# A selective-scan stage: the last unit's product with C moved into the silu step, z's matmuls first there, two spreads moved ahead

## What was changed

Three things. Unit 7 of a tile (`held`) gets its product with C on VectorE one step later, behind the first scan of the next step (the silu step, `q % UNITS == 0`), and its sums on TensorE one step later. The matmuls of z stand first in TensorE's silu step, where they stood behind the broadcast of C and the sums. Rows B3 and C1 are spread in step -2, ahead of the second half of delta, where they were in step -1. VectorE's own product of the silu step stays behind the third scan.

```diff
-    "b0": -4, "b1": -3, "b2": -2, "b3": -1, "c1": -1, "c3": 1,
+    "b0": -4, "b1": -3, "b2": -2, "b3": -2, "c1": -2, "c3": 1,
...
+def held(q):
+
+    return q % UNITS == UNITS - 1
+
+
 def due(q):
 
-    return q + 2 if on_pool(q) else q + 1
+    return q + 2 if on_pool(q) or held(q) else q + 1
...
             for w in steps():
+                t = tile_at(w, "silu")
+                if t is not None:
+                    for n, h in enumerate((1, 0)):
+                        pe.wait_ge(S["u_ready"], HALVES * t + n + 1)
+                        mm(mid_ps[h][:, :], w_z[:, C * h:C * (h + 1)], xn[:, D_CONV - 1:]).then_inc(S["z_ready"], 1)
                 q = unit(w)
                 if q is not None and not on_pool(q):
                     bcast_c(q)
...
                         convolved(t, h)
-                t = tile_at(w, "silu")
-                if t is not None:
-                    for n, h in enumerate((1, 0)):
-                        pe.wait_ge(S["u_ready"], HALVES * t + n + 1)
-                        mm(mid_ps[h][:, :], w_z[:, C * h:C * (h + 1)], xn[:, D_CONV - 1:]).then_inc(S["z_ready"], 1)
...
+                q = unit(w - 1)
+                if q is not None and held(q) and d == 0:
+                    read_out(q)
                 q = unit(w)
-                if q is not None and not on_pool(q) and d == (2 if tile_at(w, "silu") is not None else 3):
+                if q is not None and not on_pool(q) and not held(q) and d == (2 if q % UNITS == 0 else 3):
                     read_out(q)
```

## What the kernel has to compute

```python
xn = layer_norm(x)                                   # [L, 128], L = 16384
xin, z = split(xn @ W_in.T)                          # 256 channels each
u = silu(causal_conv(xin, conv_w) + conv_b)          # 4 taps
dt, B, C = split(u @ W_xproj.T)                      # 8, 16, 16 columns
delta = softplus(dt @ W_dt.T + b_dt)
# for each of 256 channels and 16 states, along L:
h = exp(delta * A) * h + (delta * u) * B
y = sum over states of h * C
out = ((y + u * D) * silu(z)) @ W_out.T
```

## Baseline

| | before |
|---|---|
| time, median of 3 runs | 2600.96 us (2559.95 to 2628.76) |
| the profiled execution, its own time | 2532.22 us |
| its span on the slowest core | 2530.4 us |
| VectorE busy | 2263.9 us (89%) |
| GpSimd busy | 2114.2 us (84%) |
| TensorE busy (matmul) | 1849.8 us (73%) |
| ScalarE busy | 1394.8 us (55%) |
| granted TensorE clock, cores | 0.864 to 0.873 |
| one tile, 920.0 to 971.6 us: VectorE, GpSimd, ScalarE busy | 48.90, 48.82, 34.76 us |
| scans (L1165), 1024 | 1261 ns each, idle ahead of them 103.9 us in all |
| matmuls of z (w_z), 600 to 1424 us | mean 618 ns, two for each half |

### One profiled run, no edit

One profiled execution on the slowest core, in us unless ns is written; L12 is line 12 of the kernel. 1 busy time (PEld: TensorE's weight loads), 2 busy tenths in 40 slices (PEclk: granted clock), 3 DMA queues, 4 the chain that ended last, 5 costly groups with the idle time before them and its releaser, 6 DMA issues.

```text
span 2530.4 us, 23899 instructions; the slowest of 8 cores (2522.5 to 2530.4 us)
## 1 busy us (share of the span) xinstructions
PE 1849.8 (73%) x6962; PEld 829.8 (33%) x6962; DVE 2263.9 (89%) x2298; ACT 1394.8 (55%) x2307; POOL 2114.2 (84%) x684
## 2 busy tenths in 40 slices
PE   1667677767677767667777767776578999788788
PEld 0222222222222222222222222222134554688577
DVE  3489999999999999999999999999969999799688
ACT  0556666666666666666666666666422222444522
POOL 1499999999999999999999999999949999665056
PEclk9778888888888888888888888888789999899889
DMA  5566777666777656677656777666510000000101
GB/s 156 92 96 118 107 120 106 95 95 110 112 114 112 99 92 103 119 107 119 101 92 97 118 106 123 103 95 95 96 47 1 1 0 1 1 1 1 34 22 47
DMA packets 123251, 205.75 MB, mean 81 GB/s; under 512 B 23792, under 2 KB 28912, under 8 KB 121968
## 3 DMA queue, kind: packets, MB, share of 16 engines
q1 hardware_dynamic: 120288, 202.72, 48.9%
q10 hardware_dynamic: 2832, 1.49, 0.3%
HBM read 13.29 MB, written 4.19 MB: 7 GB/s over the span
## 4 chain that ended last, share of the span: by engine, by line
POOL 28%; PE 27%; issue 16%; DVE 12%; DMA 7%; ACT 5%; SPq 5%; ACTq 1%; POOLq 0%; DVEq 0%
PE bank L420 27%; POOL arena L1001 10%; POOL arena L1011 6%; DMA arena<-arena 6%; POOL over L1020 5%; SPq L361 4%; DVE v_part L1299 3%; POOL arena L992 3%; POOL over L1023 3%; DVE arena L1165 2%; ACT bank L728 2%; ACT L751 2%; POOL over L1026 1%; DVE arena L1309 1%; DVE stats L1070 1%
## 5 line engine op out<-in xcount | busy, mean ns | idle before, releaser
L1165 DVE TENSOR_TENSOR_SCAN arena<-bank,state,arena 128x512 f32<-128x512 f32 x1024 | 1225.8, 1261 | 103.9 <-issue 46.5
L1001 POOL TENSOR_TENSOR arena<-arena 128x2048 f32<-128x2048 f32 x256 | 1155.5, 4538 | 41.7 <-DMA arena<-arena 41.7
L728 ACT ACTIVATE bank<-arena,a_neg 128x512 f32<-128x512 f32 x1024 | 700.2, 688 | 538.0 <-DVE arena L1165 532.8
L420 PE MATMUL bank<-arena,w_c 128*128 128x512 f32 x704 | 404.3, 710 | 179.0 <-DVE arena L1181 177.1
L1011 POOL TENSOR_TENSOR arena<-arena 128x2048 f32<-128x2048 f32 x96 | 433.5, 4516 | 62.5 <-ACT state L717 62.5
L420 PE MATMUL bank<-arena,sum_sel 128*32 128x512 f32 x2048 | 303.1, 680 | 218.1 <-DVE arena L1173 214.9
L1173 DVE TENSOR_TENSOR arena<-arena,bank 128x2048 f32<-128x2048 f32 x160 | 361.5, 2259 | 1.6 <-PE bank L420 1.6
L420 PEld LDWEIGHTS bank<-arena,w_c 128*128 128x128 f32 x704 | 157.8, 230 | 381.5 <-DVE arena L1181 205.1
L420 PE MATMUL bank<-v_part,w_hl 128*128 128x256 f32 x1728 | 229.9, 294 | 36.5 <-DVE v_part L1299 34.0
L420 PEld LDWEIGHTS bank<-v_part,w_hl 128*128 128x128 f32 x1728 | 220.3, 200 | 52.2 <-DVE v_part L1299 41.9
L420 PE MATMUL bank<-arena,c_sel 128*128 128x512 f32 x320 | 196.6, 701 | 19.5 <-DVE arena L1173 19.4
(11 more groups left out here) (148 smaller groups left out, 2338.2 us busy)
## 6 DMA issues: line engine op xcount, KB each, us to landing
arena<-arena SPq DMA_DIRECT2D x512, 256.0 KB, 4.7
arena<-arena SPq DMA_DIRECT2D x768, 64.0 KB, 4.0
xres<-in_x SPq DMA_DIRECT2D x8, 1024.0 KB, 12.2
out<-arena SPq DMA_DIRECT2D x16, 256.0 KB, 2.0
arena<-over SPq DMA_DIRECT2D x32, 64.0 KB
arena<-in_w SPq DMA_DIRECT2D x2, 576.0 KB, 4.6
arena<-in_t_rot SPq DMA_DIRECT2D x1, 1024.0 KB, 6.5
arena<-in_conv_rows ACTq DMA_DIRECT2D x1, 512.0 KB
```

The costliest lines, as they stand in the source:

```text
L420: return pe.matmul(dst, lhs, rhs, start=start, stop=stop)
L728: act.activation(da_ps[i % DA_BANKS][:, :], delta_rep[h][:, d, :], ACT.Exp, scale=a_neg[:, QUADS * k + d:QUADS * k + d + 1]).then_inc(S["d ...
L1001: pool.tensor_tensor(chain[q % X_BUFS], du_rep[h], b_sb[g].unsqueeze(1).broadcast_to([C, QUADS, T]), ALU.mult).then_inc(S["drive_ready"], 1)
L1165: dve.tensor_tensor_scan(x, da_ps[i % DA_BANKS][:, :], x, state[:, QUADS * k + d:QUADS * k + d + 1], ALU.mult, ALU.add).then_inc(S["scan_r ...
```

## On the chip

New time over old: 0.987, so faster.

The kernel after took 2499.72 us (median of 6 runs, 2499.25 to 2505.20). The ratio to the kernel before is 0.987, with a 95% interval of 0.984 to 0.990: about 33 us less. The profiled execution of after took 2499.57 us with a span of 2497.8 us, against 2532.22 and 2530.4 us.

A forecast was written before the change was run, and what follows sets the result against it. It took a loop between GpSimd and VectorE, through the silu step's wait for ScalarE's decay, to bound the kernel. From a 2601 us median it counted 0.7 us a tile, 22 us over 32 tiles, and predicted 2576 us, between 2525 and 2608.

The forecast's parts named there:

- the silu step's wait: VectorE's 1.20 us wait for ScalarE's decay in the silu step, claimed to lie on the loop that sets the tile's period.
- A gain of 0.7 us a tile, 22 us: In the silu step, a wait of 0.5 us replaces one of 1.20; 0.7 us gained per tile, 22 us over 32 tiles.
- new wait: VectorE's wait for the broadcast of C behind z: ready at 933.2, wanted at 932.74, so 0.5 us.
- the held product is only moved: The held unit's 2.26 us product on VectorE goes into the silu step; claimed to be the same work, only moved.
- the earlier spreads count for nothing: They end GpSimd's 0.80 us wait for a row of B, but it then waits for the save anyway; nothing counted.
- The way to the other side: At TensorE's lower clock z and C take twice as long, the product waits over 3 us; 1 us more a tile, about 2635 us.
- The length of a tile: 32 tiles of about 51.6 us each, with VectorE and GpSimd both busy for nearly 49 of them.
- The level: Whole kernel: 2576 us predicted, between 2525 and 2608, from a 2601 us median of widely spread runs.

## Looking back

### Why the prediction was right about the change and wrong about the level

**Main cause.** The kernel gained because TensorE, which runs its matmuls in the order written, starts z's matmuls 1.2 us sooner in every tile. ScalarE cannot load its exp table and make the next decays until silu(z) is done, VectorE's last scan of the step waits for such a decay, the state save waits for the scan and GpSimd's product for the save; GpSimd then works without a gap until the next tile's first drive, which VectorE's scans need: in the trace of after VectorE's scan at 904.48 starts 0.1 us behind the end of that drive. With z's matmuls alone moved, the kernel took 0.9893 of the time before (interval 0.9875 to 0.9910), 27 of the 33 us. With the broadcast of C done twice ahead of z instead, so that z came 0.9 us later, it took 1.0125 of it. About 4 us more of the gain come once, at the start, from the two rows spread earlier. The Trainium skill states the rule behind this, in "PSUM — Partial Sum Buffer", section "Engine vs sequencer instructions": weight loads may go ahead, but matmuls start and complete in program order. The trace agrees: before, the silu that z waits for had ended by about 930.2 us, and z still started at 931.44, behind the broadcast of C (from 929.47) and the sums (from 930.44).

**That the silu step's wait sets the tile: right.** In the kernels before and after and in six variants of them the tile is 53.35 us plus VectorE's waits in that step, for the broadcast of C and for the last decay, to within 0.03 us. They range from 0.06 to 2.05 us.

**A gain of 0.7 us a tile, 22 us: the mechanism right, the size too small.** The tile gained 0.94 us, and the kernel 33. The forecast was that a new wait of VectorE for the broadcast of C, which now runs behind z, replaces the wait of 1.20 us for the decay. The mis-sized term is this new wait, put at 0.5 us and measured at 0.28. It was added up from the lengths of the rows, 1.99 us for z and 1.04 for the broadcast, but in the trace these groups overlap at their ends: after, the broadcast starts 1.82 us after z (914.22 against 912.40). Replacing 1.20 by 0.28 gives 0.92 us a tile, and 31 tiles make 28.5 us.

**That the held product is only moved: right.** With unit 7's product and its sums moved alone, the kernel took 1.0004 of the time before (0.9993 to 1.0015).

**That the earlier spreads count for nothing: right for every tile, short by a few us at the start.** With the spreads of B3 and C1 moved alone, the kernel took 0.9983 (0.9958 to 1.0009). GpSimd's wait for a DMA fell by 31.5 us and its wait for the save grew by 28.2 us. Only in the first tile did the earlier row save something: there GpSimd had waited 7.23 us for it in the kernel before. About 4 us of the full change's gain are of this kind.

**The way to the other side: it did not come.** The fear was a low TensorE clock under z and the broadcast, with a wait of over 3 us and a tile 1 us longer. By its own numbers a wait of 3 in place of 1.20 would have made it nearer 2. In the traces of before and after the median matmul of z took 593 ns, and the silu step shown of after had a granted clock of 1.00, so the price did not fall due. With z and the held product moved but not the spreads, one core had a mean granted clock of 0.84, and there the product did wait 1.64 us for the broadcast.

**The length of a tile: wrong, without consequence.** The prediction gave it as 51.6 us, the width of the window that had been looked at, not the distance between two equal instructions, which is 54.6 us. In a whole tile VectorE and GpSimd are each busy for 51.8 of it, not for nearly 49 of 51.6.

**The level: wrong.** The time came out at 2499.7 us, below the stated range of 2525 to 2608 us. The forecast started from a median of 2601 us over three runs of which the profiled execution, at 2532.22 us, was not one; it named the spread but took the median as its base. The forecast of 2576 us is also 25 us below that median, where its terms add up to 22. The ratio that it implied, 0.990, is at the edge of the measured interval of 0.984 to 0.990, and the outcome is the one to which it gave 0.79, within 2%.

### What to carry to other kernels

When one wait of an engine disappears after a change and the time falls by as much, that is no proof: in a loop of engines every member's idle time falls by about the same sum. Undo or do each part alone, and add a known delay to the suspected link; a link on the loop answers in both directions. Compare means over many tiles too: the delay that cost 0.86 us in one tile cost 1.14 on the mean. Where an engine issues in order, look at what stands ahead of the instruction that a table switch or another engine's long detour waits for, and move the work that nobody needs yet (here the sums) behind it. Measure a period between two equal instructions, and take no level from the median of a few scattered times.

### What the runs showed of the hardware that was not expected

After the change TensorE kept its clock in a place that the change does not touch. The matmuls of dt stand one step behind the silu step; this is their line in the answer by tile, of before:

```profile
L420 PE MATMUL bank<-arena,w_dt x128: 592/1061/1193, 73.4 to 1762.8; 128*128 128x512 f32 x128
```

and of after (shortest, median and longest in ns):

```profile
L425 PE MATMUL bank<-arena,w_dt x128: 592/592/667, 72.1 to 1729.1; 128*128 128x512 f32 x128
```

The row of one group, before:

```profile
941.26 3.65 PE L420 MATMUL bank<-arena,w_dt 128*128 128x512 f32 x4 [2.38 <-ACT arena L781]
```

and after:

```profile
922.56 1.52 PE L425 MATMUL bank<-arena,w_dt 128*128 128x512 f32 x3 [1.10 <-ACT arena L786]
```

The view of stretches, before (us of the stretch; busy us of TensorE, its weight loads, VectorE, ScalarE and GpSimd; granted clock; share and GB/s of DMA):

```profile
941.00:945.00 4.00, 3.74 (x8) 1.26 (x12) 4.00 (x4) 3.13 (x7) 4.00 (x2) 0.57 0.00 0
```

and the same stretch of the step after the change:

```profile
922.20:926.20 4.00, 2.95 (x12) 0.83 (x12) 4.00 (x5) 3.14 (x7) 4.00 (x2) 1.00 0.00 0
```

Before, the clock was at 1.2 GHz for most of this stretch (mean 0.57), behind 2.38 us without a matmul; with the change it stayed at 2.4 GHz (1.00), behind 1.10 us without one. The median of 592 ns also stands in the kernel with z between the broadcast and the sums, that of 1061 ns also in the one with the broadcast done twice. It is not a part of the gain: the difference of tile and waits is 53.35 us with either, and the waits of VectorE from 600 to 1400 us name none for dt or delta in either trace. That the shorter pause kept the clock is not shown. One kernel speaks against the pause alone: with only the held product and its sums moved, TensorE idled as long ahead of these matmuls (75.6 us in 32 waits, before 77.8 in 32), and their median was 667 ns.

A switch of ScalarE's table cost 1.3 us, twice a tile: 1.28 us for the load, with the next activation 0.01 to 0.02 us behind it and the load itself 0.02 us behind the save. The Trainium skill, "ScalarE: Activation LUTs", section "What ACT_TABLE_LOAD costs", gives about 1283 ns for the load, which agrees, and about 1380 ns of drain on top, which no trace here shows as time between instructions; the measurement decides, and in this loop the switch is worth 1.3 us.
